# Second half of a projection in plain 32-bit products, with the routing of the first half beside it

## What was changed

Batches 0 to 15 stay as they were. For batches 16 to 31 (`HB` is 16):

- TensorE takes one f32 product where it took three (`project_plain`): 4 products per batch in place of 12, x_s as it is against weights `w_f` that are multiplied by d.
- GpSimd makes these weights (`folded_weights`, `w_f`: one product of 512 columns a partition and one copy of the 16 router columns, four buffers) in place of `x_lo` and the router columns. `x_hi` goes.
- ScalarE copies z out of PSUM (`z_copy`), in place of VectorE's eviction with d; it loses the partials, its two early `row_hot` and the scaling of `hot`.
- VectorE has no evictions after batch 15. It does the second group's picks and everything after them in one piece, with all eight `row_hot` (to buffers of their own), the scaling of `hot` and two wide partials.
- TensorE's products of the routing now stand in the projection: `ranks` behind batch 18, `parts` 0 to 3 behind 26, `columns` behind 27, `parts` 4 to 7 behind 28, `table` behind 29.
- SP: the d of group 3 and both stores of z go ahead of x tiles; the weight quarters 1 to 3 of the first expert wait until the last `w_f` is made, since the projection's weights now lie where these land.

The diff, without declarations, buffers and renamed numbers:

```diff
             load_x(2, 3)
+            load_d(3)
+            store_z(0)
             load_x(3, 0)
             load_x(3, 1)
-            load_d(3)
-            store_z(0)
+            store_z(1)
             load_x(3, 2)
             load_x(3, 3)
-            store_z(1)
-
-            for k in range(NQ):
-                load_weights(0, k)
+
+            load_weights(0, 0)
             sp.dma_start(b1_all[:], b1).then_inc(s_expert_bias, 16)
             sp.dma_start(b2_all[:].rearrange("p e d -> p (e d)"),
                          b2.rearrange("(a e) d -> a (e d)", a=1).to_broadcast([P, E * D])).then_inc(s_expert_bias, 16)
+            sp.wait_ge(s_wf, HB * N_FOLD)
+            for k in range(1, NQ):
+                load_weights(0, k)
...
-            for b in range(B):
+            def folded_weights(b):
+                if b >= HB + NW:
+                    pool.wait_ge(s_zps, b - NW + 1)
+                if b % U == 0:
+                    pool.wait_ge(s_drep[b // U], 16)
+                pool.tensor_tensor(out=w_f[b % NW][:, :, 0:D], in0=w_sb[:],
+                                   in1=d_rep[:, b // U % 2, b % U:b % U + 1, 0:D].to_broadcast([P, DC, D]),
+                                   op=ALU.mult).then_inc(s_wf, 1)
+                pool.tensor_copy(w_f[b % NW][:, :, D:ZW], m_f32[:, :, b - HB, :]).then_inc(s_wf, 1)
...
-
-
-            for n, g in enumerate(EARLY_POOL):
-                pool.wait_ge(s_zps, B)
-                pool.wait_ge(s_rowf, 1)
-                for t in range(TG):
-                    for k in range(TOPK):
-                        ins = pool.tensor_scalar(row_hot3[n][:, t, k, :], iota_row[:],
-                                                 row_f[:, k, g * TG + t:g * TG + t + 1], None, ALU.is_equal)
-                ins.then_inc(s_rowhot3, 1)
+            pool.wait_ge(s_mf32, DC)
+            for b in range(HB, B):
+                folded_weights(b)
+
 
...
+            def z_copy(b):
+                act.wait_ge(s_zps, b + 1)
+                g, u = b // U, b % U
+                if b == (NG - 1) * U:
+                    act.wait_ge(s_zst[0], 16)
+                act.activation(z_of_group[g][:, u * ST:(u + 1) * ST, :], z_at(b), ACT.Copy).then_inc(s_zcopy, 1)
+
+            def exps(g):
+                act.wait_ge(s_pick, g * N_PICK + 3)
+                act.activation(expo[:, 0:GT], logit[:, 0:GT], ACT.Exp).then_inc(s_exp, 1)
...
+            for b in range(HB, HB + NS - 1):
+                act.wait_ge(s_zps, b - NS + 1)
+                x_s_of(b)
+            for b in range(HB, B):
+                z_copy(b)
+                if b + NS - 1 < B:
+                    act.wait_ge(s_zps, b)
+                    x_s_of(b + NS - 1)
+                if b == HB:
+                    exps(1)
+                if AT_COLUMN <= b < AT_COLUMN + 4:
+                    col_of_of(0, (b - AT_COLUMN) // 2, (b - AT_COLUMN) % 2)
             act.wait_ge(s_bias, N_BIAS * 16)
-            act.wait_ge(s_negrow, 1)
...
-            for b in range(B):
+            for b in range(HB):
                 z_of(b)
                 if b == U:
                     dve.wait_ge(s_pickc, 2)
-                if U <= b < 3 * U:
...
-            position(10, 0)
-            position(11, 0)
-            last(s_place)
-            row_hot_of(0, EARLY_DVE[0])
-            row_hot_of(0, EARLY_DVE[1])
-            position(12, 0)
+                        pick_step(n, 0)
+            for n in range(1, N_PICK + 1):
+                pick_step(n, 1)
+            dve.wait_ge(s_pick, 2 * N_PICK)
+            for n in (1, 2, 4, 5, 6, 7, 8, 9, 10, 11, 12):
+                position(n, 0)
+            dve.wait_ge(s_hot, 2)
+            for k in range(TOPK):
+                dve.tensor_scalar(hot[:, k, :, 1], hot[:, k, :, 0], row_no[:, 0:1], None, ALU.mult).then_inc(s_hot2, 1)
...
-            row_hot_of(0, EARLY_DVE[2])
-            row_hot_of(0, EARLY_DVE[3])
-            row_hot_of(0, EARLY_DVE[4])
+            last(s_place)
+            for g in range(HG):
+                row_hot_of(0, g)
+
+            def partials(n):
+                dve.wait_ge(s_part, (n + 1) * BG)
+                dve.tensor_tensor(out=partial[:, n * BG * P:(n + 1) * BG * P].rearrange("p (g r) -> p g r", g=BG),
+                                  in0=part_ps[n].rearrange("p (g r) -> p g r", g=BG),
+                                  in1=weight_j[:, n * BG:(n + 1) * BG].unsqueeze(2).to_broadcast([P, BG, P]),
+                                  op=ALU.mult).then_inc(s_psb, BG)
+
+            partials(0)
             early_tables()
+            partials(1)
             dve.wait_ge(s_colps, 1)
             step(dve.tensor_copy(col_j[:, 0:HG], col_ps[:, 0:HG]), s_colj)
...
+            def project_plain(b):
+                pe.wait_ge(s_xs, (b + 1) * DC)
+                pe.wait_ge(s_wf, (b - HB + 1) * N_FOLD)
+                if b < HB + 2:
+                    pe.wait_ge(s_z, (b - HB) * 2 + HB - 2)
+                else:
+                    pe.wait_ge(s_zcopy, b - HB - 1)
+                for j in range(ST):
+                    for c in range(DC):
+                        ins = pe.matmul(z_at(b)[:, j, :], x_s[b % NS][:, c, j * P:(j + 1) * P], w_f[b % NW][:, c, :],
+                                        start=(c == 0), stop=(c == DC - 1))
+                ins.then_inc(s_zps, 1)
...
+            for b in range(HB, B):
+                project_plain(b)
+                if b == AT_RANK:
+                    ranks(0)
+                if b == AT_PARTS[0]:
+                    pe.wait_ge(s_hot2, TOPK)
+                    for g in range(BG):
+                        parts(0, g)
+                if b == AT_COLUMN + 4:
+                    columns(0)
+                if b == AT_PARTS[1]:
+                    for g in range(BG, HG):
+                        parts(0, g)
+                if b == AT_TABLE:
+                    table(0)
```

More of the change, by code:

```diff
@@ L85, in bass_adaln_moe_ffn @@
     NB_MIN = -(-TOPK * T // TB)
[L86 to L89, removed]
     ACT_HI = (3, 6, 7)
     LATE_ACT = (8, 9, 12)
-    EARLY_DVE = tuple(g for g in range(HG) if g not in EARLY_ACT + EARLY_POOL)
     LATE_DVE = tuple(g for g in range(HG, NTG) if g not in LATE_ACT)
+    HB = B // 2
+    AT_RANK = HB + 2
+    AT_COLUMN = HB + 7
+    AT_PARTS = (HB + 10, HB + 12)
+    AT_TABLE = HB + 13
     INIT = 8
@@ L128, in bass_adaln_moe_ffn @@
         dwr = sb("dwr", [P, DC, B, E], f32, start)
+        w_sb = sb("w_sb", [P, DC, D], f32, start)
         start.close()
         raw = [sb(f"raw{k}", [P, QW], f32) for k in range(NQ)]
+        early = ExitStack()
+        early_row_hot = [sb(f"early_row_hot{g}", [P, TG, TOPK, P], bf16, early) for g in range(HG)]
+        early.close()
         w_hi = [sb(f"w_hi{k}", [P, QW], f32r) for k in range(NQ // 2)]
@@ L219, in bass_adaln_moe_ffn @@
         x_buf = sb("x_buf", [P, U // XG, DC, XG * S], f32, stage_a)
+        w_f = [sb(f"w_f{u}", [P, DC, ZW], f32, stage_a) for u in range(NW)]
         x_s = [sb(f"x_s{u}", [P, DC, S], f32, stage_a) for u in range(NS)]
@@ L234, in bass_adaln_moe_ffn @@
         b2_r = sb("b2_r", [P, Q, D], f32, stage_b)
+        row_hot = [sb(f"row_hot{g}", [P, TG, TOPK, P], bf16, stage_b) for g in range(HG)]
+        away = sb("away", [P, TG, TOPK, P], bf16, stage_b)
         hot = sb("hot", [P, TOPK, HT, 2, E, 2], bf16, stage_b)
@@ L238, in bass_adaln_moe_ffn @@
         col_of = sb("col_of", [P, NT, 2, E, 2], bf16, stage_b)
[L239 to L242, removed]
         col_hot_early = sb("col_hot_early", [P, HG, NSC1], bf16, stage_b)
@@ L1395, in table @@
                 ins.then_inc(s_tab, 1)
-            pe.wait_ge(s_hot2, TOPK)
-            for g in range(HG):
-                parts(0, g)
-                if g == BG - 1:
-                    columns(0)
-            table(0)
+            for b in range(HB, B):
[7 more added lines that the diff above has]
+                if b == AT_COLUMN + 4:
+                    columns(0)
+                if b == AT_PARTS[1]:
[3 more added lines that the diff above has]
+                    table(0)
             def second_half(b, c):
```

147 lines of the change are left out of this document (52 added, 95 removed).

## The program it belongs to

```python
# x: (32, 256, 256), cond: (32, 256); E = 8 experts, top 2 of them per token
ys = cond * 256**-0.5
d = rsqrt(einsum('bi,io->bo', ys * ys, weight * weight) + 1e-8)
z = einsum('bsi,io->bso', x * ys[:, None, :], weight) * d[:, None, :]      # the projection
logits = z @ Wr + br
route_w = softmax(logits); the two largest of 8, scaled to sum 1           # the routing
h = relu(z @ W1[e] + b1[e]);  y = h @ W2[e] + b2[e]                        # the experts
out = x + sum over the two experts of route * y
```

## Baseline

| what | value |
|---|---|
| time, median of 3 runs | 952.39 us (951.58 to 953.37) |
| profiled execution | 952.91 us, its span 951.1 us |
| PE busy | 894.1 us (94% of the span) |
| DVE busy | 752.1 us (79%) |
| ACT busy | 580.8 us (61%) |
| POOL busy | 541.6 us (57%) |
| granted TensorE clock, mean | 0.977 of full speed |

### Its profile

How to read it: one execution, slowest core, us unless ns; L and a number is a source line. 1 busy time by engine, 2 the same in 40 slices (tenths; PEclk the granted TensorE clock), 3 DMA queues, 4 the chain that set the end, 5 groups by cost and what they waited for, 6 DMA issues and landing times.

```text
span 951.1 us, 20960 instructions
## 1 busy us (share of the span) xinstructions
PE 894.1 (94%) x6510; PEld 884.2 (93%) x6510; DVE 752.1 (79%) x1438; ACT 580.8 (61%) x1019; POOL 541.6 (57%) x453
## 2 busy tenths in 40 slices
PE   5982999999999999999999999999999999999993
PEld 4972889999999999999999999999999999999993
DVE  3777679889888778878888878888888788788783
ACT  5856566678876656556556556556565565565561
POOL 6873344535445246666656657657656656566572
PEclk9996899999999999999999999999999999999997
DMA  7895575944354354423444334234334234244232
GB/s 247 286 334 192 183 219 117 270 107 103 80 133 86 72 141 84 88 52 83 89 95 84 50 89 89 48 86 89 55 80 92 51 84 88 51 100 78 45 45 22
DMA packets 52072, 104.26 MB, mean 110 GB/s; under 512 B 7104, under 2 KB 34272, under 8 KB 51264
## 3 DMA queue, kind: packets, MB, share of 16 engines
q0 software_dynamic: 27360, 38.36, 24.4%
q1 hardware_dynamic: 20544, 61.09, 19.5%
q10 hardware_dynamic: 4128, 4.33, 1.4%
HBM read 75.78 MB, written 36.35 MB: 118 GB/s over the span
## 4 chain that ended last, share of the span: by engine, by line
PE 81%; DMA 5%; DVE 4%; issue 3%; ACT 2%; POOL 2%; ACTq 1%; SPq 0%; DVEq 0%; POOLq 0%
PE psum L1447 13%; PE psum L1460 13%; PE psum L1462 12%; PE psum L1461 12%; PE psum L1449 12%; PE psum L1448 12%; PE psum L1426 2%; DMA out<-in_x 2%; DMA x_buf<-in_xT 1%; PE psum L1344 1%; PE psum L1345 1%; POOL out L591 1%; PE psum L1346 1%; DMA raw<-in_experts 1%; DMA z_row<-z_rows,idx_early 1%
## 5 line engine op out<-in xcount | busy, mean ns | idle before, releaser
L790 ACT ACTIVATE h<-psum,b_all 128x384 f32<-128x384 f32 x376 | 218.1, 580 | 278.4 <-PE psum L1449 238.9
L1460 PE MATMUL psum<-w_hi,h_hi 128*128 128x256 f32 x1128 | 318.4, 282 | 2.4 <-DVE h_lo L1282 2.1
L1462 PE MATMUL psum<-w_hi,h_lo 128*128 128x256 f32 x1128 | 318.3, 282 | 0.0
L1461 PE MATMUL psum<-w_lo,h_hi 128*128 128x256 f32 x1128 | 317.9, 282 | 0.0
L1447 PE MATMUL psum<-z_hi,w_hi 128*128 128x384 f32 x752 | 258.5, 344 | 3.1 <-DVE z_lo L1239 2.1
L1233 DVE TENSOR_TENSOR w_lo<-raw,w_hi 128x1024 fp32r<-128x1024 f32 x190 | 232.4, 1223 | 27.9 <-ACT w_hi L727 25.8
L1448 PE MATMUL psum<-z_lo,w_hi 128*128 128x384 f32 x752 | 254.0, 338 | 0.0
L1449 PE MATMUL psum<-z_hi,w_lo 128*128 128x384 f32 x752 | 253.9, 338 | 0.0
L591 POOL DMA_INDIRECT out<-y,idx_put x102 | 225.3, 2209 | 49.1 <-POOL idx_put L587 26.7
L1282 DVE TENSOR_TENSOR h_lo<-h,h_hi 128x384 fp32r<-128x384 f32 x376 | 209.9, 558 | 22.8 <-ACT h L790 11.0
L1460 PEld LDWEIGHTS psum<-w_hi,h_hi 128*128 128x128 f32 x1128 | 212.9, 189 | 4.3 <-DVE h_lo L1282 3.7
(11 more groups left out here) (201 smaller groups left out, 827.3 us busy)
## 6 DMA issues: line engine op xcount, KB each, us to landing
raw<-in_experts SPq DMA_DIRECT2D x64, 512.0 KB
x_buf<-in_xT SPq DMA_DIRECT2D x16, 512.0 KB, 7.5
d_rep<-d_rows SPq DMA_DIRECT2D x4, 1056.0 KB, 7.6
z_rows<-z_all ACTq DMA_DIRECT2D x2, 2112.0 KB, 14.7
z_rows<-z_all SPq DMA_DIRECT2D x1, 2112.0 KB, 13.3
z_rows<-z_once SPq DMA_DIRECT2D x1, 2112.0 KB, 11.1
out<-y,idx_put POOLq DMA_INDIRECT x102
z_row<-z_rows,idx_get POOLq DMA_INDIRECT x99
```

The costliest lines, as they stand in the source:

```text
L790: act.activation(h[c % NHP][:], h_ps[c % HP][:, 0:TB], ACT.Relu, bias=b1_all[:, ds(e, 1), c]).then_inc(s_relu, 1)
L1460: pe.matmul(yp, hi, w2(w_hi, c), start=(c == 0), stop=False)
L1461: pe.matmul(yp, hi, w2(w_lo, c), start=False, stop=False)
L1462: ins = pe.matmul(yp, lo, w2(w_hi, c), start=False, stop=(c == HC - 1))
```

## Forecast, written ahead of the run

Bound: the front, ahead of the first block, by late x tile, routing and gather. idx_early at 80.3, + 7.2 + 1.0 gives rows at 88.5 against 96.1: 7.6 off 952.9 is 945.3, median 944.8; range 941 to 949.5.

## Measured

New time over old: 0.9947, so faster.

The changed kernel takes 948.45 us (median of 5, 946.42 to 949.42) where the kernel before took 953.37 beside it (951.58 to 955.29): a ratio of 0.9947, 95% interval 0.9926 to 0.9968. That is 4.9 us faster, against 7.6 forecast; 948.45 lies in the range of 941.0 to 949.5, near its upper end. The profiled execution took 946.42 us, 6.5 less than the one of before, with a span of 944.6; the traces show 5.4 of that at the first block, and the rest was not traced to a stage.

A forecast was written before the change was run, and what follows sets the result against it.

The forecast's parts named there:

- VectorE's line: VectorE from its last first-group pick to idx_early: 47.4 + 26.8 work + 1.2 gaps + 3.1 waits + 1.6 handoffs = 80.1.
- Three new waits: VectorE's steps between 60 and 67 wait for GpSimd's products three more times, 3.1 us in all.
- Rival (c): VectorE held by GpSimd: seven full waits, 9.0 us in place of 3.1, idx_early at 86, time 950.5; chance 0.05.
- A plain batch: TensorE's one-product batches: 1.82 us each, from records 0.22 apart; the other end was 3.55.
- rival (a): Late transfer: batch 28's tile (costs 2 to 4 us) or gather in a full queue (3 more); 948 to 951.5; chance 0.12.
- rival (a)'s first sign: TensorE waiting for x_s at batch 24 or 28.
- Behind the fourth `row_hot` the sum: TensorE's end of the routing: 71.1 + 3.4 for routing products + 5.5 for batches 27 to 29 = 80.0.
- Rival (d): Batches 19 to 29 at the plain product's first price, 1.73 us more each, after a pause; some 960; chance 0.07.
- 7.2 quiet + 1.0: First gather, table to landed rows: 7.2 us as before plus 1.0 delay (bounds 0 and 4), rows at 88.5.
- the forecast's own case: Rows of the first block 7.6 us earlier, time 944.8, bounds 942.5 to 948; chance 0.62.
- The chain of copies: Copies of x behind the second gather, then the second expert's weights, move earlier with it: copy 3 at 93 to 95.
- rival (e): Copies 1 and 2 land after 101.66 and hold the second expert's weights: copy 3 at 101, time 952; chance 0.04.

The follow-up runs named there:

- h1: Changed kernel with the sixteen copies of z out of PSUM for batches 16 to 31 back on VectorE; 949.91 us, ratio 0.9975 to the kernel before.
- e3: Changed kernel without GpSimd's 512-column product of w_f for batches 20 to 31, so their z is not the reference's; 942.61 us, run once.
- f4: Changed kernel with TensorE's products of batches 25 and 26 done twice; 949.04 us, ratio 0.9965 to the kernel before.
- f2: f1 with all copies of x from the second on behind the second gather, two in flight at a time; 942.53 us, ratio 0.9907 to the kernel before.
- e1: Changed kernel with weight quarters 2 and 3 issued ahead of the wait for the last w_f, quarter 1 behind it; 945.79 us, run once.
- e4: Changed kernel with parts 0 to 3 and columns one batch later; 942.32 us run once; "again", timed in rounds, 946.24 us, ratio 0.994 to the kernel before.
- f1: Changed kernel with e4's later parts and columns and e1's early quarters together; 946.1 us, ratio 0.9925 to the kernel before.
- f3: f1 with copies 1 and 2 of x also ahead of the wait for the last w_f, behind quarters 2 and 3; 944.6 us, ratio 0.9921.
- e2: e1 with copies 1 and 2 of x moved behind the second gather, copies one after the other; 956.08 us, run once.
- g1: f2 with unread products on TensorE, 13 behind batch 31 and 8 behind the transposes; 941.87 us, ratio 0.9888 to the kernel before.

## Review

### Why the prediction was right in kind and short in size

**VectorE's line held.** The prediction counted 26.8 us of work and 3.1 of waits for GpSimd, 29.9 busy; measured 29.87. It gave 1.2 us of gaps and 1.6 of handoffs, 2.8 idle; measured 2.54 of 32.41. idx_early was forecast at 80.3 and came at 79.8. Of its terms only the scaling of `hot` was off (0.6 for 0.9). What the sum didn't say is where the 9.1 us between the two stretches come from: VectorE's busy time fell by only 2.6 (32.49 to 29.87), its idle by 6.5 (9.0 to 2.5). h1 shows the same from the other side.

**GpSimd.** Three new waits of about 1.0 us were forecast. Against e3, col_i, more and the second column lost 1.07, 1.07 and 1.05: 3.2. By the Trainium skill (SBUF — State Buffer, Who interferes with whom) a VectorE instruction with at most one SBUF input does not contend with GpSimd, but only outside the 2-port modes, which it says `tensor_scalar` can enter. rest_i and col_i are `tensor_scalar` steps with one input, and they waited (0.99 and 1.36 against 0.29), as the exception allows; that they ran in such a mode no run here shows. The eight `row_hot`, whose second input is in PSUM, took 1.14 each beside two of GpSimd's products and 1.14 without them in e3, as the page has it. Rival (c) did not come: the waits stood singly.

**TensorE.** A plain batch takes 1.78 us (1.82 forecast), the eviction on ScalarE 0.60 (0.7). By the four passes of the Trainium skill (FP8 and Floating Point Precision, TensorE Precision Notes) the estimate was 1.99; the trace gives 1.78 / 1.49 = 1.2 times three products, not 4 / 3. The first x_s of batch 24 started at 61.06, where its tile was put at 60.5 to 62, and TensorE waited 1.58 us (the row names `w_f`, which was long made; what came last was ScalarE's copy of batch 22, behind that x_s): rival (a)'s first sign, absorbed, since `row_hot` was later. Behind the fourth `row_hot` the sum came out by luck, since two errors cancel: the routing's products were put at 3.4 and took 1.5, the three batches at 5.5 and took 7.3, because batch 27 ran in part at the lower clock.

**Rival (d) came in small.** Its mechanism, a pause that brings the lower clock, was there, but at the wait for `row_hot` and for one batch (3.4 us for 1.78), not at `ranks` and for eleven. It moved idx_early little, as far as the runs tell: f4, without it but with 3.6 us more of products, had the table at the same time.

**The step that failed: the gather.** The prediction put "7.2 quiet + 1.0". Measured are 90.7 - 79.8 = 10.9: the 1.0 was 3.7. Bounds of 0 to 4 were right, the choice in them was not: it was taken "by the nearest row, the quiet landing of 2.83", though the same paragraph had weight quarters and copies under way. The row that was nearer in kind was the tile that took 14.15 in a full queue. By the corrected sum the rows are due at 88.5 + 2.7 = 91.2 (90.7 measured) and the time is 944.8 + 2.7 = 947.5; what is left to 948.45 is within the spread of the runs, 946.42 to 949.42. That is the second half of rival (a), a gather in a full queue, and the measured time lies in its 948 to 951.5 and just outside the 942.5 to 948 of the forecast's own case. The range held it only because it took in the lower end of (a). Against (a) stood "no byte is added": true, but the earlier gather met bytes that before had landed ahead of it.

Why 3.7: the trace's view of the DMA queues shows it. q0 carries the gathers, q1 what SP issues; a line gives the packets that begin in a stretch, their MB and their time as a share of that of 16 engines (a packet's time is put where it begins, so a share can exceed 100%). The changed kernel from 80.7, the issue of the first gather, to 85.5:

```profile
q1 hardware_dynamic: 598, 1.98, 110.7%
```

From 85.5 to 87.0, and from 88.4 to 90.7 (between 87.0 and 88.4 no packet begins; 16 of q1 with next to no bytes are left out of the last stretch):

```profile
q1 hardware_dynamic: 32, 1.05, 169.5%
q0 software_dynamic: 32, 0.14, 23.6%
...
q0 software_dynamic: 112, 0.27, 43.8%
```

And 0.1 us of copy 1, from 83.8 to 83.9:

```profile
q1 hardware_dynamic: 1, 0.07, 162.6%
```

One packet of 0.07 MB is 162.6% of 16 engines' 0.1 us: it holds its engine for 2.6 us. A copy of 1 MB is sixteen such packets; copy 1's begin between 83.2 and 83.9, copy 2's between 86.1 and 86.8. The gathers move nothing until copy 1's are through, 32 packets before copy 2's close the engines again, and 112 behind those. In f2, with no copy beside them, the same 144 packets begin between 81.5 and 85.4. So the gather's rows wait for whole packets of the copies. The rows of all runs side by side, in us, from their traces (the start of copy 2's last large packet read to 0.1 us):

| run | idx_early | copies 1, 2 issued | copy 2's last packet | last gather issued | to landing | rows |
|---|---|---|---|---|---|---|
| changed kernel | 79.61 | 79.39 | 86.7 | 83.34 | 7.36 | 90.70 |
| f4 | 79.70 | 79.44 | 86.9 | 83.43 | 7.51 | 90.94 |
| e1 | 80.33 | 79.04 | 85.6 | 84.07 | 6.15 | 90.22 |
| h1 | 84.16 | 81.74 | 88.6 | 87.88 | 5.12 | 93.00 |
| e4 again | 81.10 | 76.65 | 83.5 | 84.82 | 3.11 | 87.93 |
| e3 | 78.55 | 74.62 | 83.3 | 82.28 | 4.99 | 87.27 |
| e4 | 78.07 | 74.50 | 83.0 | 81.80 | 5.23 | 87.03 |
| f1 | 78.99 | 73.77 | 82.9 | 82.71 | 4.24 | 86.95 |
| f3 | 78.72 | 66.44 | 80.2 | 82.45 | 4.80 | 87.25 |
| e2 | 79.94 | behind it | behind it | 83.67 | 2.86 | 86.53 |
| f2 | 78.85 | behind it | behind it | 82.58 | 2.80 | 85.38 |
| g1 | 79.27 | behind it | behind it | 83.00 | 2.81 | 85.81 |

In the first eight rows the rows of z land 4.0 to 4.6 us after copy 2's last packet begins, though the last gather was issued anywhere from 3.5 us before that to 1.3 after it. (In e4 again it would hardly have landed sooner without the copies: 84.82 + 2.8 = 87.6.) Where that holds, an idx_early that moves without the copies moves nothing: in h1 it is 4.5 us later than in the changed kernel, copies and rows 2.3. In f3 the copies are through earlier, but quarter 1 and the zero rows stand behind them in SP's queue: issued by 73.6, they begin at 81.1. From 81.0 to 83.5, and from 83.5 to 87.3, where 213 smaller packets of q1 are left out:

```profile
q1 hardware_dynamic: 379, 0.70, 72.5%
...
q0 software_dynamic: 144, 0.41, 29.2%
```

There too the gathers begin when most of what stood ahead has begun; why they did not get in between these smaller packets is not shown.

The chain of copies moved along with the second gather, as forecast (rival (e) is out: copy 3 started at 96.3), though at 96.3 and not at 93 to 95, as the rows came at 90.7 and not at 87 to 90.

### What to carry to other kernels

When an earlier result starts a small transfer that everything waits for, price it by what is in flight at its new start, not at its old one; look at what the same edit moves into that time, and at how long one packet of it holds an engine (2.6 us here). Moving the bulk away from it pays only if the bulk has another place to go: e2 won 4.2 us at the gather and lost 7.5 at the second expert's weights, until f2 ran the copies in pairs and had the weights issued at 112.81. And what an engine sheds is worth less than its busy time where the shed work had overlapped the engine's other steps or stood in its waits.

### What the runs showed that was not expected

- More work on TensorE made a stretch no longer: with f4's 3.6 us of added products batch 27 ran at the full clock, and idx_early stayed at 79.7.
- Which batch runs at the lower clock changes between executions of one kernel: batch 27 in the changed kernel, none in e4's first trace, batch 29 in its second. The waits ahead of it do not decide it alone: batch 29 stands behind waits of 0.58 and 0.83 us in e4 again (its record 3.54 us) and of 0.59 and 0.83 in f1 (2.05). The six timed runs of e4 reach from 943.91 to 950.75 us.
- Thirteen copies of 0.70 us between VectorE's steps moved its last step by 4.5 us: they overlap the steps, and with them the waits for GpSimd fell on other steps and were 1.7 us less in all.
